# Attention and expert routing on one core: the second scores set 14 slots behind the first in place of 16

## Chip, cores and metric

The kernel runs on one core of a Trainium2 chip. The metric is the device time of one execution in microseconds. Three executions of the kernel before took 222.93, 223.42 and 226.29 us, so the median is 223.42 us. Lower is better.

## What is computed

The input `x` has 16 batches of 128 rows (features) and 256 columns (positions). Each batch passes through an attention layer in which queries, keys and values are the same projection, with a mask `cond`. Then come a router that picks one of 8 experts for each row, that expert's gated feed-forward, and an addition of `x`.

```python
q = xt @ Wq.T                                       # B=16, T=256, 8 heads of 16
scores = scale * einsum('bhqd,bhkd->bhqk', qh, qh)
logits = (scores * cmask + (1.0 - cmask) * NEG) * rmask
attn = softmax(logits, axis=-1)
ctx = einsum('bhqk,bhkd->bhqd', attn, qh)
out = transpose(ctx @ Wo.T)
logits = einsum('th,eh->te', out_rows, router_w)    # 2048 rows, 8 experts
expert, weight = top_idx[:, 0], softmax(top2)[:, 0]
result = x + weight * down[expert](silu(gate[expert](row)) * up[expert](row))
```

## The kernel before

All engines run written-out instruction lists that meet by semaphores. The first stage, up to about 150 us, is the attention with its routing; the second gathers rows by expert in 23 tiles and runs the feed-forward on them. The change touches the first stage alone.

**Slots and steps.** The lists of TensorE (L691 to L723), ScalarE (L873 to L896) and VectorE (L1186 to L1220) all walk the same double loop: step `s` from 0 to 19 (`STEPS = B + 4`), and in it slot `h` from 0 to 7, one slot for each head. In a slot of step `s` TensorE does the following.

- `scores_for_max(s, h)`, called the first scores below (L590): two products into bank `h % 2`. VectorE takes row maxima from the bank (`reduce_max`, L952). TensorE may write head n only when the maxima of head n-2 are done.
- `scores_for_exp(s - 2, h)`, the second scores (L601): the same product with three more rows, one for the mask and two that subtract the row maximum, into bank `2 + h % 2`. ScalarE takes the exponential from the bank (`exponential`, L820). Head n waits for the exponential of head n-2.
- Small work at fixed slots: `apply_probs` (L613, probabilities times values, 16 products, for half of the heads), `turn_products` (L625) with `normalize` on VectorE behind it, `turn_context` (L635), `project_out` (L646), and for batches to come `project_q` (L556) and `turn_values` (L566). The top of a slot's list is always the first scores, then the second.

**The way of the maxima.** When VectorE has reduced head 7 of batch b, GpSimd splits the maxima into two bf16 parts (`split_max`, L336), TensorE turns them at slot 1 of step b+1 (`turn_max`, L581), VectorE copies them to `max_rows` (`copy_max`, L959), and ScalarE issues a DMA at slot 2 (`write_max`, L850 to L853). It writes two rows of the batch's `stack` tensor. The second scores of head 0 wait for it (`max_in`, L604). In the kernel before these stand at slot 0 of step b+2.

**The other DMAs.** Each batch's `stack` is filled by 12 DMAs of 64 KB, six issued from SP and six from ScalarE's own list, of which two stand at slots 0 and 1, just ahead of `write_max`. There are five such tensors. SP's list (L536 to L549) also issues, in every step, loads of `x` and the mask, one load of expert weights (`load_experts`, L508, up to 352 KB), and in some steps `write_x` (512 KB) and `write_row` (530 KB).

**The end of the stage.** Behind the last first scores come the second scores of batches 14 and 15 alone, then what is left of the batches behind them, the early ranking (`rank_early`, `early_counts`, `early_places`), and the table that says which rows the first tiles gather (`table_early`, `early_tokens`). The two score functions are in the code printed here.

Of the kernel before, what the change touches and what calls it, by code (L numbers as in the profile page):

```python
# [17 lines left out]
NH = 8  # L18
DK = P // NH
KEPT = 8  # L20
PER_STACK = 3
AHEAD = 6

# [20 lines left out]
def adaln_ffn(nc, x, cond, wqT, woT, routerT, guT, dnT, out):  # L46
    B, D, T = x.shape
# [18 lines left out]
    NE = 13  # L66
# [7 lines left out]
    with ctx:  # L74
# [187 lines left out]
        STEPS = B + 4  # L262

        def there(b):
            return 0 <= b < B

        def write_of(b):

# [284 lines left out]
        def _(pe):  # L553
            t_ = nc.tensor

            def project_q(b):  # L556
                pe.wait_ge(x_in[b % NX], 16 * (b // NX + 1))
                if b == 0:
                    pe.wait_ge(wq_in, 16)
                elif b == 3:  # L560
                    pe.wait_ge(q_copied, q_count(1))
                elif b > 3:
                    pe.wait_ge(q_copied, q_count(b - 1))
                t_.matmul(q_home(b)[:, 0:T], wq_sb[:, :], x_sb[:, b % NX, :], start=True, stop=True).then_inc(q_done, 1)
# [36 lines left out]
            def scores_for_exp(b, h):  # L601
                k, n = b % NSTACK, NH * b + h
                if h == 0:
                    pe.wait_ge(max_in[b % 2], 16 * (b // 2 + 1))  # L604
                    pe.wait_ge(mask_in[k], 16 * (b // NSTACK + 1))
                if n >= 2:
                    pe.wait_ge(exp_done, n - 1)
                for q in range(NT):
                    mm = t_.matmul(bank[2 + h % 2][:, q * T:(q + 1) * T], stack[k][0:ROWS2, 0, h, q * P:(q + 1) * P],  # L609
                                   stack[k][0:ROWS2, 1, h, :], start=True, stop=True)  # L610
                mm.then_inc(s2_done, 1)

            def apply_probs(b, g):  # L613
                pe.wait_ge(exp_done, NH * b + HG * (g + 1))
                if g == 0:
                    pe.wait_ge(v_copied, b + 1)
                    if b > 0:
                        pe.wait_ge(pv_copied, b)
                for k in range(NT):
                    for c in range(HG):  # L620
                        mm = t_.matmul(bank[PV][c * VC:(c + 1) * VC, g * T:(g + 1) * T], v_sb[:, b % NV, k, HG * g + c, :],  # L621
                                       probs[:, HG * g + c, k, :], start=(k == 0), stop=(k == NT - 1))
                mm.then_inc(pv_done, 1)

            def turn_products(b):  # L625
                pe.wait_ge(pv_copied, b + 1)
                if b > 0:
                    pe.wait_ge(h_copied, b)
                for q in range(NT):
                    for g in range(NG):  # L630
                        mm = t_.transpose(bank[POST][:, (q * NG + g) * P:(q * NG + g + 1) * P],
                                          pv_sb[:, g, q * P:(q + 1) * P], ident[:, :])
                mm.then_inc(pvT_done, 1)
# [12 lines left out]
            def project_out(b):  # L646
                pe.wait_ge(cx_copied, b + 1)
                if b == 0:
                    pe.wait_ge(wo_in, 16)
                t_.matmul(bank[POST][:, 0:HL], wo_sb[:, :], cx_sb[:, :], start=True, stop=True).then_inc(h_done, 1)  # L650
# [16 lines left out]
            def table_early():  # L667
                pe.wait_ge(early_cols_made, 1)
                pe.wait_ge(lo_hot_made, HOT)
                pe.wait_ge(rest_hot_made, NE - HOT)  # L670
                for b in range(NE):
                    mm = t_.matmul(bank[1][:, 0:2 * ET], lo_hot[:, b, :], cols_e[:, b, :, :].rearrange("p a s -> p (a s)"),
                                   start=(b == 0), stop=(b == NE - 1))
                mm.then_inc(table_done, 1)
# [15 lines left out]

            for s in range(STEPS):  # L691
                for h in range(NH):
                    if there(s):
                        scores_for_max(s, h)
                    if there(s - 2):
                        scores_for_exp(s - 2, h)
                    elif s < 2:
                        keep_warm(2)
                    if h == 1 and there(s - 3):
                        apply_probs(s - 3, 1)  # L700
                    if h == 1 and there(s - 1):
                        turn_max(s - 1)
                    if h == 2:
                        if there(s + 3):
                            project_q(s + 3)
                        if s == B + 2:
                            table_early()
                    if h == 3 and s == B:
                        rank_early()
                    if h == 3 and there(s - 3):  # L710
                        turn_products(s - 3)
                        if s == B + 2:
                            keep_warm(3)
                    if h == 4 and there(s):
                        turn_values(s)
                    if h == 6 and there(s - 2):
                        apply_probs(s - 2, 0)
                    if h == 5 and there(s - 3):
                        turn_context(s - 3)
                        if s == B + 2:  # L720
                            keep_warm(2)
                    if h == 0 and there(s - 4):
                        project_out(s - 4)  # L723

            def expert_of(n):
                return pe.value_load(expert_i[0:1, n:n + 1], min_val=0, max_val=E - 1)
# [71 lines left out]
        def _(act):  # L798
# [73 lines left out]

            for s in range(STEPS):  # L873
                for h in range(NH):
                    if there(s - 2):
                        exponential(s - 2, h)
                    if h < 2 and s >= 1 and there(s + 1):
                        stack_part(act, s + 1, 1, h + 4)
                    if h == 1 and there(s - 4):
                        copy_hidden(s - 4)  # L880
                    if h == 1 and there(s - 3):
                        copy_products(s - 3)
                    if h == 2 and there(s + 3):
                        copy_q(s + 3)
                    if h == 2 and there(s - 1):
                        write_max(s - 1)
                    if h >= 4 and there(s + 2):
                        if h == 4:
                            need_parts(act, s + 2)
                        stack_part(act, s + 2, 1, h - 4)  # L890
                    if h == 5 and there(s - 4) and last_of_group(s - 4):
                        exp_gap(s - 4)
                    if h == 5 and there(s):
                        copy_v(s)
                    if h == 6 and there(s - 3):
                        copy_context(s - 3)  # L896

            def copy_got(n):
                act.wait_ge(g_turned, n + 1)
# [30 lines left out]
        def _(dve):  # L930
# [254 lines left out]

            for s in range(STEPS):  # L1186
                for h in range(NH):
                    if there(s):
                        reduce_max(s, h)
                    if h == 1 and there(s - 4):  # L1190
                        find_top(s - 4)
                        if s >= B:
                            find_gap(s - 4)
                            find_best(s - 4)
                            mark_best(s - 4)
                            if s - 4 >= NE:
                                add_tokens(s - 4)
                    if h == 1 and there(s - 1):
                        copy_max(s - 1)
                    if h == 2 and s == B + 1:  # L1200
                        early_low(0, 4)
                        early_high()
                    if h == 2 and s == B + 2:
                        early_tokens()
                    if h == 3 and there(s - 3):
                        normalize(s - 3)
                    if h == 4 and there(s - 4) and s < B:
                        find_best(s - 4)
                        if last_of_group(s - 4):
                            find_gap(s - 4)  # L1210
                            mark_best(s - 4)
                    if h == 4 and s == B:
                        early_counts()
                        early_places()
                    if h == 4 and s == B + 1:
                        early_low(4, HOT)
                        find_experts(0, ET, edge[0:1, 1:E + 1])
                        not_early()
                    if h == 7 and there(s - 4) and last_of_group(s - 4):
                        make_gate(s - 4)  # L1220

            def activate(n):
                dve.wait_ge(silu_done, n + 1)
# [53 lines left out]
```

## Time and profile before

| what | value |
|---|---|
| median of the runs shown | 223.42 us (222.93 to 226.29) |
| the profiled execution's own time | 223.85 us |
| its span, first to last instruction | 222.1 us |
| TensorE matmul busy | 207.8 us (94% of the span) |
| VectorE busy | 139.8 us (63%) |
| ScalarE busy | 133.2 us (60%) |
| GpSimd busy | 113.1 us (51%) |
| mean granted TensorE clock | 0.992 |

The profiled execution lies 0.43 us above the median, and its span 1.75 us below its own time. Busy shares are averages over two stages with different limits, and matmuls overlap one another, so their busy time is not their cost. The distance from one start to the next on TensorE is.

### The profile page before, as it was taken

What the parts mean: (1) busy time and instruction counts of PE and PEld (TensorE: products, weight loads), DVE (VectorE), ACT (ScalarE), POOL (GpSimd) and SP (SyncE); (2) the same over time, 40 slices, a digit from 0 to 9 for tenths busy, and PEclk for the clock granted to TensorE, in tenths of its full rate; (3) what the DMA queues carried; (4) which work ended last, traced back from release to release, by engine and by line L of the source; (5) the groups of instructions that cost most, each with busy time, mean ns of one, the idle gap of its engine ahead of it and who ended that gap; (6) DMA issues with size and microseconds to landing.
All of it is one profiled execution on the core that took longest, in us unless ns stands there. A gap on an engine that the chain in (4) does not pass through costs nothing.

```text
span 222.1 us, 5349 instructions
## 1 busy us (share of the span) xinstructions
PE 207.8 (94%) x1723; PEld 150.0 (68%) x1723; DVE 139.8 (63%) x376; ACT 133.2 (60%) x289; POOL 113.1 (51%) x203
## 2 busy tenths in 40 slices
PE   7997899999999999999999998988899999999970
PEld 5896767677667757766766774537677777777750
DVE  2877878787778868878877884664662233323330
ACT  2260378888788878888788887863533343434310
POOL 5674755475356546427500011305527777777752
PEclk9999999999999999999999999999999999999996
DMA  5786565859887799965896402002807655543210
GB/s 157 184 189 150 140 182 141 233 154 251 212 215 192 197 254 251 240 170 160 237 258 183 135 4 99 27 26 78 238 25 200 185 146 156 159 133 104 80 45 0
DMA packets 44843, 34.39 MB, mean 155 GB/s; under 512 B 6076, under 2 KB 42831, under 8 KB 44816
## 3 DMA queue, kind: packets, MB, share of 16 engines
q1 hardware_dynamic: 26752, 18.77, 31.8%
q10 hardware_dynamic: 15120, 7.04, 13.0%
q0 software_dynamic: 2944, 8.24, 12.9%
q8 instruction: 15, 0.25, 0.5%
q14 instruction: 12, 0.10, 0.1%
HBM read 16.91 MB, written 7.28 MB: 109 GB/s over the span
## 4 chain that ended last, share of the span: by engine, by line
PE 64%; DMA 8%; POOL 8%; issue 7%; SPq 5%; ACT 3%; DVE 2%; POOLq 1%; ACTq 1%
PE bank L743 12%; PE bank L621 10%; PE bank L609 8%; PE bank L597 8%; PE bank L762 5%; PE bank L764 4%; PE bank L579 3%; SPq L457 3%; PE bank L642 2%; PE bank L734 2%; PE bank L754 2%; DMA stack<-max_rows 2%; ACT probs L824 2%; PE bank L650 2%; DMA stack<-parts 2%
## 5 line engine op out<-in xcount | busy, mean ns | idle before, releaser
L956 DVE TENSOR_REDUCE row_max<-bank 128x2 f32<-128x512 f32 x128 | 84.6, 685 | 16.1 <-PE bank L597 15.4
L824 ACT ACTIVATE probs<-bank 128x512 f32<-128x512 f32 x128 | 75.7, 598 | 18.9 <-PE bank L609 15.4
L597 PE MATMUL bank<-stack 96*128 96x256 bf16 x256 | 49.3, 273 | 1.7 <-DMA stack<-parts 1.6
L609 PE MATMUL bank<-stack 99*128 99x256 bf16 x256 | 48.4, 272 | 0.5 <-DMA stack<-max_rows 0.2
L621 PE MATMUL bank<-probs,v_sb 128*32 128x256 f32 x512 | 34.3, 385 | 0.2 <-ACT probs L824 0.2
L597 PEld LDWEIGHTS bank<-stack 96*128 96x128 bf16 x256 | 21.7, 98 | 13.9 <-DVE row_max L956 6.3
L743 PE MATMUL bank<-gu_sb,gotT 128*128 x92 | 31.1, 460 | 0.0
L323 POOL TENSOR_TENSOR qm<-q_sb,cond_all 128x256 f32<-128x256 f32 x15 | 11.2, 746 | 36.8 <-ACT q_sb L809 36.8
L609 PEld LDWEIGHTS bank<-stack 99*128 99x128 bf16 x256 | 24.0, 97 | 6.9 <-ACT probs L824 3.4
L579 PE MATMUL bank<-ident 128*128 128x128 f32 x148 | 21.3, 286 | 1.8 <-POOL ident L307 1.6
L621 PEld LDWEIGHTS bank<-probs,v_sb 128*32 128x32 f32 x512 | 13.4, 109 | 12.7 <-issue 3.8
L579 PEld LDWEIGHTS bank<-ident 128*128 128x128 f32 x148 | 19.4, 202 | 2.6 <-POOL ident L307 1.6
L743 PEld LDWEIGHTS bank<-gu_sb,gotT 128*128 128x128 f32 x92 | 15.8, 190 | 4.9
L908 ACT ACTIVATE silu<-bank 128x176 f32<-128x176 f32 x23 | 7.3, 318 | 19.5 <-PE bank L743 19.5
L1227 DVE SCALAR_TENSOR_TENSOR act_sb<-silu,stack,bank 128x176 f32<-128x176 f32 x15 | 6.0, 397 | 19.7 <-ACT silu L908 19.7
L421 POOL DMA_INDIRECT out<-stack,put_i x15 | 14.9, 995 | 6.3 <-issue 3.7
L902 ACT COPY gotT<-bank 128x256 f32<-128x256 f32 x23 | 8.6, 373 | 14.9 <-PE bank L734 14.8
L412 POOL DMA_INDIRECT stack<-rows_dram,take_i x15 | 14.5, 969 | 4.6 <-issue 3.7
L412 POOL DMA_INDIRECT got<-rows_dram,take_i x8 | 7.9, 986 | 17.2 <-DVE take_i L1121 9.8
L762 PE MATMUL bank<-dn_sb,actT 128*128 x46 | 13.8, 382 | 0.0
L764 PE MATMUL bank<-dn_sb,actT 128*128 x46 | 13.7, 379 | 0.0
L343 POOL CAST max_parts<-row_max 128x16 bf16<-128x16 f32 x16 | 3.2, 197 | 20.3 <-DVE row_max L956 19.7
(160 smaller groups left out, 305.0 us busy)
## 6 DMA issues: line engine op xcount, KB each, us to landing
stack<-parts SPq DMA_DIRECT2D x96, 64.0 KB, 3.0
stack<-parts ACTq DMA_DIRECT2D x96, 64.0 KB, 3.1
gu_sb<-in_guT SPq DMA_DIRECT2D x8, 352.0 KB, 4.2
x_sb<-in_x SPq DMA_DIRECT2D x16, 128.0 KB, 3.8
rows_dram<-in_x SPq DMA_DIRECT2D x4, 512.0 KB, 5.1
rows_dram<-h_sb SPq DMA_DIRECT2D x3, 530.0 KB, 4.0
cond_all<-in_cond SPq DMA_DIRECT2D x12, 128.0 KB, 4.1
dn_sb<-in_dnT SPq DMA_DIRECT2D x4, 256.0 KB, 4.0
```

Of the source, the lines that this page charges most:

```text
L323: g.tensor_tensor(qm[:, k, :], q_sb[:, b % NQ, :], cond_all[:, b % NCOND, :], ALU.mult).then_inc(qm_made, 1)
L412: g.indirect_dma_start(home(n, 0, ROW), None, rows, bass.IndirectOffsetOnAxis(ap=take_i[:, n:n + 1], axis=0)).then_inc(got_in[n], 16)
L421: g.indirect_dma_start(out_rows, bass.IndirectOffsetOnAxis(ap=put_i[:, n:n + 1], axis=0), home(n, XROW, ROW), None, bounds_check=TOK - 1, ...
L579: t_.matmul(bank[3][:, 0:P], ident[:, :], ident[:, :], start=True, stop=True)
L597: mm = t_.matmul(bank[h % 2][:, q * T:(q + 1) * T], stack[k][0:ROWS, 0, h, q * P:(q + 1) * P], stack[k][0:ROWS, 1, h, :], start=True, stop ...
L609: mm = t_.matmul(bank[2 + h % 2][:, q * T:(q + 1) * T], stack[k][0:ROWS2, 0, h, q * P:(q + 1) * P], stack[k][0:ROWS2, 1, h, :], start=True ...
L621: mm = t_.matmul(bank[PV][c * VC:(c + 1) * VC, g * T:(g + 1) * T], v_sb[:, b % NV, k, HG * g + c, :], probs[:, HG * g + c, k, :], start=(k ...
L743: mm = t_.matmul(bank[1 + m2][:, 0:I2], gotT[:, m2, k, :], gu_sb[:, k, bass.ds(e, 1), :].rearrange("p a i -> p (a i)"), start=(k == 0), st ...
L762: t_.matmul(bank[4 + m2][:, 0:T], actT[:, m2, 0, :], dn_sb[:, bass.ds(e, 1), :].rearrange("p a t -> p (a t)"), start=True, stop=False)
L764: t_.matmul(bank[4 + m2][:, 0:T], actT[:, m2, 1, :], dn2_sb[:, bass.ds(e, 1), :].rearrange("p a t -> p (a t)"), start=False, stop=True).th ...
L824: a.activation(probs[:, h, :, :].rearrange("p k t -> p (k t)"), bank[2 + h % 2][:, 0:NT * T], ACT.Exp, scale=float(DK) ** -0.5).then_inc(e ...
L956: v.tensor_reduce(row_max[:, b % 2, h, :], bank[h % 2][:, 0:NT * T].rearrange("p (q k) -> p q k", q=NT), AX.X, ALU.max).then_inc(max_done, 1)
```

## The change

In every slot the new helper `after(s, h)` gives the step and slot two slots later, called `z` and `j`. All work from the second scores on is now placed by `z` and `j`; the first scores, `turn_max`, `project_q`, `turn_values`, `write_max`, `copy_q`, `copy_v` and the stacking DMAs stay by `s` and `h`. So the second scores of a batch begin at slot 6 of step b+1. The loops end two slots sooner. In slot 1, `turn_max` and `copy_max` now stand ahead of what they stood behind. The lists of SP and GpSimd are unchanged.

```diff
+SOONER = 2
+        def after(s, h):
+            return divmod(s * NH + h + SOONER, NH)
 # TensorE
             for s in range(STEPS):
                 for h in range(NH):
+                    z, j = after(s, h)
+                    if z == STEPS:
+                        break
                     if there(s):
                         scores_for_max(s, h)
-                    if there(s - 2):
-                        scores_for_exp(s - 2, h)
-                    elif s < 2:
+                    if there(z - 2):
+                        scores_for_exp(z - 2, j)
+                    elif z < 2:
                         keep_warm(2)
-                    if h == 1 and there(s - 3):
-                        apply_probs(s - 3, 1)
                     if h == 1 and there(s - 1):
                         turn_max(s - 1)
+                    if j == 1 and there(z - 3):
+                        apply_probs(z - 3, 1)
...
-                    if h == 3 and there(s - 3):
-                        turn_products(s - 3)
+                    if j == 3 and there(z - 3):
+                        turn_products(z - 3)
...
                     if h == 4 and there(s):
                         turn_values(s)
-                    if h == 6 and there(s - 2):
-                        apply_probs(s - 2, 0)
-                    if h == 5 and there(s - 3):
-                        turn_context(s - 3)
+                    if j == 6 and there(z - 2):
+                        apply_probs(z - 2, 0)
+                    if j == 5 and there(z - 3):
+                        turn_context(z - 3)
...
-                    if h == 0 and there(s - 4):
-                        project_out(s - 4)
+                    if j == 0 and there(z - 4):
+                        project_out(z - 4)
 # ScalarE
-                    if there(s - 2):
-                        exponential(s - 2, h)
+                    if there(z - 2):
+                        exponential(z - 2, j)
                     if h < 2 and s >= 1 and there(s + 1):
                         stack_part(act, s + 1, 1, h + 4)
-                    if h == 1 and there(s - 4):
-                        copy_hidden(s - 4)
-                    if h == 1 and there(s - 3):
-                        copy_products(s - 3)
+                    if j == 1 and there(z - 4):
+                        copy_hidden(z - 4)
+                    if j == 1 and there(z - 3):
+                        copy_products(z - 3)
                     if h == 2 and there(s + 3):
                         copy_q(s + 3)
                     if h == 2 and there(s - 1):
...
 # VectorE
                     if there(s):
                         reduce_max(s, h)
...
                     if h == 1 and there(s - 1):
                         copy_max(s - 1)
+                    if j == 1 and there(z - 4):
+                        find_top(z - 4)
...
-                    if h == 3 and there(s - 3):
-                        normalize(s - 3)
+                    if j == 3 and there(z - 3):
+                        normalize(z - 3)
```

## Rows read from the trace of the kernel before

**Rows 1.** Stretches: us, then busy us and instructions of each engine, granted clock, DMA share, GB/s.
```profile
19.87:25.92 6.05, 6.05 (x53) 5.72 (x54) 5.02 (x9) 0.75 (x2) 2.61 (x5) 1.00 0.46 115
25.92:32.55 6.63, 5.88 (x56) 3.60 (x54) 5.14 (x10) 4.61 (x9) 4.12 (x12) 1.00 0.71 195
...
95.62:103.43 7.81, 7.81 (x81) 5.54 (x79) 6.52 (x17) 6.63 (x14) 3.73 (x9) 1.00 0.62 161
...
134.05:140.97 6.92, 6.32 (x65) 3.38 (x63) 4.38 (x28) 5.67 (x12) 1.68 (x6) 1.00 0.23 80
```

**Rows 2.** TensorE in order of time, one step: start us, us, line, what, count.
```profile
97.04 1.07 PE L621 MATMUL bank<-probs,v_sb 128*32 128x256 f32 x16
98.04 0.23 PE L588 MATMUL bank<-ident_b,max_parts 128*128 128x128 bf16 x1
98.11 0.38 PE L597 MATMUL bank<-stack 96*128 96x256 bf16 x2
...
98.55 0.60 PE L564 MATMUL bank<-x_sb,wq_sb 128*128 128x256 f32 x2
98.98 0.38 PE L597 MATMUL bank<-stack 96*128 96x256 bf16 x2
...
99.42 0.60 PE L631 MATMUL bank<-ident,pv_sb 128*128 128x128 f32 x4
...
100.30 0.38 PE L572 MATMUL bank<-ident,q_sb 128*128 128x128 f32 x2
100.52 0.38 PE L597 MATMUL bank<-stack 96*128 96x256 bf16 x2
...
100.97 0.63 PE L642 MATMUL bank<-turn_rt,ctx_sb 128*128 128x136 f32 x4
...
101.98 1.07 PE L621 MATMUL bank<-probs,v_sb 128*32 128x256 f32 x16
...
103.65 0.38 PE L609 MATMUL bank<-stack 99*128 99x256 bf16 x2
```

**Rows 3.** ScalarE and its DMA queue in order of time, same step.
```profile
98.18 0.59 ACT L831 COPY pv_sb<-bank 128x512 f32<-128x512 f32 x1
98.75 0.60 ACT L824 ACTIVATE probs<-bank 128x512 f32<-128x512 f32 x1
99.19 0.67 ACTq L853 DMA_DIRECT2D stack<-max_rows  x1
```

**Rows 4.** VectorE in order of time, same step.
```profile
98.31 0.21 DVE L963 COPY max_rows<-bank 32x128 bf16<-32x128 bf16 x1
98.53 0.69 DVE L956 TENSOR_REDUCE row_max<-bank 128x2 f32<-128x512 f32 x1
...
100.06 0.26 DVE L970 RECIPROCAL rsum<-bank 128x16 f32<-128x16 f32 x1
100.36 0.42 DVE L972 TENSOR_TENSOR ctx_sb<-bank,rsum 128x256 f32<-128x256 f32 x1
```

**Rows 5.** Waits, longest first: engine, line, releaser, us in total, times, longest.
```profile
PEld bank L609 <- DMA stack<-max_rows: 0.5, 1, 0.5
```

**Rows 6.** Chain of waits, 75 to 80.25 us: start us, us, what.
```profile
75.37 4.78 DMA stack<-max_rows
```

**Rows 7.** TensorE in order of time around the same place.
```profile
79.62 0.38 PE L597 MATMUL bank<-stack 96*128 96x256 bf16 x2
80.20 0.39 PE L609 MATMUL bank<-stack 99*128 99x256 bf16 x2 [0.20 <-DMA stack<-max_rows]
```

**Rows 8.** DMA issues of 75 to 81 us: count, size of each, median us to landing.
```profile
rows_dram<-in_x SPq DMA_DIRECT2D x1, 512.0 KB, 5.2
...
stack<-parts ACTq DMA_DIRECT2D x5, 64.0 KB, 4.6
```

**Rows 9.** DMA issues of 51 to 56 us.
```profile
stack<-parts ACTq DMA_DIRECT2D x3, 64.0 KB, 3.8
```

**Rows 10.** DMA issues of 83 to 88 us.
```profile
stack<-parts ACTq DMA_DIRECT2D x3, 64.0 KB, 4.0
```

**Rows 11.** DMA issues of 99 to 104 us.
```profile
stack<-parts ACTq DMA_DIRECT2D x4, 64.0 KB, 2.2
```

**Rows 12.** All 192 stacking DMAs of the run.
```profile
DMA to landing us min/median/max: 2.0/3.1/5.5
```

More of the change, by code:

```diff
@@ L692, in _ @@
                 for h in range(NH):
+                    z, j = after(s, h)
+                    if z == STEPS:
+                        break
                     if there(s):
                         scores_for_max(s, h)
-                    if there(s - 2):
-                        scores_for_exp(s - 2, h)
-                    elif s < 2:
+                    if there(z - 2):
+                        scores_for_exp(z - 2, j)
+                    elif z < 2:
                         keep_warm(2)
-                    if h == 1 and there(s - 3):
-                        apply_probs(s - 3, 1)
                     if h == 1 and there(s - 1):
                         turn_max(s - 1)
[L703 to L708, printed above, removed]
+                    if j == 1 and there(z - 3):
+                        apply_probs(z - 3, 1)
+                    if h == 2 and there(s + 3):
+                        project_q(s + 3)
+                    if j == 2 and z == B + 2:
+                        table_early()
+                    if j == 3 and z == B:
                         rank_early()
-                    if h == 3 and there(s - 3):
-                        turn_products(s - 3)
-                        if s == B + 2:
+                    if j == 3 and there(z - 3):
+                        turn_products(z - 3)
+                        if z == B + 2:
                             keep_warm(3)
@@ L715, in _ @@
                         turn_values(s)
-                    if h == 6 and there(s - 2):
-                        apply_probs(s - 2, 0)
-                    if h == 5 and there(s - 3):
-                        turn_context(s - 3)
-                        if s == B + 2:
+                    if j == 6 and there(z - 2):
+                        apply_probs(z - 2, 0)
+                    if j == 5 and there(z - 3):
+                        turn_context(z - 3)
+                        if z == B + 2:
                             keep_warm(2)
-                    if h == 0 and there(s - 4):
-                        project_out(s - 4)
+                    if j == 0 and there(z - 4):
+                        project_out(z - 4)
             def expert_of(n):
@@ L874, in _ @@
                 for h in range(NH):
-                    if there(s - 2):
-                        exponential(s - 2, h)
+                    z, j = after(s, h)
+                    if z == STEPS:
+                        break
+                    if there(z - 2):
+                        exponential(z - 2, j)
                     if h < 2 and s >= 1 and there(s + 1):
                         stack_part(act, s + 1, 1, h + 4)
-                    if h == 1 and there(s - 4):
-                        copy_hidden(s - 4)
-                    if h == 1 and there(s - 3):
-                        copy_products(s - 3)
+                    if j == 1 and there(z - 4):
+                        copy_hidden(z - 4)
+                    if j == 1 and there(z - 3):
+                        copy_products(z - 3)
                     if h == 2 and there(s + 3):
@@ L890, in _ @@
                         stack_part(act, s + 2, 1, h - 4)
-                    if h == 5 and there(s - 4) and last_of_group(s - 4):
-                        exp_gap(s - 4)
+                    if j == 5 and there(z - 4) and last_of_group(z - 4):
+                        exp_gap(z - 4)
                     if h == 5 and there(s):
                         copy_v(s)
-                    if h == 6 and there(s - 3):
-                        copy_context(s - 3)
+                    if j == 6 and there(z - 3):
+                        copy_context(z - 3)
             def copy_got(n):
@@ L1187, in _ @@
                 for h in range(NH):
+                    z, j = after(s, h)
+                    if z == STEPS:
+                        break
                     if there(s):
                         reduce_max(s, h)
[L1190 to L1197, printed above, removed]
                     if h == 1 and there(s - 1):
                         copy_max(s - 1)
-                    if h == 2 and s == B + 1:
+                    if j == 1 and there(z - 4):
+                        find_top(z - 4)
+                        if z >= B:
+                            find_gap(z - 4)
+                            find_best(z - 4)
+                            mark_best(z - 4)
+                            if z - 4 >= NE:
+                                add_tokens(z - 4)
+                    if j == 2 and z == B + 1:
                         early_low(0, 4)
                         early_high()
-                    if h == 2 and s == B + 2:
+                    if j == 2 and z == B + 2:
                         early_tokens()
-                    if h == 3 and there(s - 3):
-                        normalize(s - 3)
[L1207 to L1212, printed above, removed]
+                    if j == 3 and there(z - 3):
+                        normalize(z - 3)
+                    if j == 4 and there(z - 4) and z < B:
+                        find_best(z - 4)
+                        if last_of_group(z - 4):
+                            find_gap(z - 4)
+                            mark_best(z - 4)
+                    if j == 4 and z == B:
                         early_counts()
                         early_places()
-                    if h == 4 and s == B + 1:
+                    if j == 4 and z == B + 1:
                         early_low(4, HOT)
@@ L1218, in _ @@
                         not_early()
-                    if h == 7 and there(s - 4) and last_of_group(s - 4):
-                        make_gate(s - 4)
+                    if j == 7 and there(z - 4) and last_of_group(z - 4):
+                        make_gate(z - 4)
             def activate(n):
```

## The prediction

> **What bounds the kernel now.** I cut the attention stage into its steps, from one head 0 of the first scores to the next, and read the engines' busy time in each. A step in the middle takes 7.81 us and TensorE is busy in all of it, VectorE in 6.52 and ScalarE in 6.63 [rows 1]. So TensorE's own list is the bound there, and a wait in front of TensorE adds its full length. At both ends it is otherwise. Step 1, with first scores alone, takes 6.05 us, and there TensorE fills itself with warming products. The step in which only second scores are left takes 6.92 us [rows 1]. Step 2, the first with both kinds of scores, takes 6.63.
>
> Next I read TensorE in order of time. Two products of scores cost 0.22 us from start to start, not the 0.38 of their row: L597 and L609 together are 0.44 a slot (98.11 to 98.55). Small work costs, again by starts: `turn_max` 0.07, `project_q` 0.43 (98.55 to 98.98), `turn_products` 0.44 (99.42 to 100.30 less one slot of scores), `turn_values` 0.22, `turn_context` 0.46, one `apply_probs` 1.00 with about 0.1 of lead (97.04 to 98.04, and 100.97 to 101.98 is `turn_context`, a slot and that lead) [rows 2].
>
> Last come the waits and the chain. The DMA of the row maxima is already at its edge: once it took 4.78 us from issue to landing [rows 6], and the second scores began 0.58 us behind the first in place of 0.22 [rows 7]; the weight load ahead of one of them waited 0.5 us [rows 5].
>
> **Part 1, two slots fewer.** Before, there are 16 slots with first scores alone, 112 with both, and 16 with second alone; after, 14, 114 and 14. What lies behind, by `z` and `j`, is unchanged, and so is the feed-forward. A slot costs 6.05/8 = 0.76, 7.81/8 = 0.98 and 6.92/8 = 0.87 us [rows 1]. The change is 2 x (0.98 - 0.76 - 0.87) = -1.3 us. If the two slots won at the start cost as little as a slot of step 2 (6.63/8 = 0.83), it is 2 x (0.83 - 0.76 - 0.87) = -1.6. If the drain is held by its chain over copies and normalizing as much as by slots, half of the 1.74 us there is lost and -0.4 is left. I take -1.2.
>
> **Part 2, another order in the step.** The sum of TensorE's work in a step is the same. Its spacing is not, since `turn_products` moves from slot 3 to 1, `turn_context` from 5 to 3, the two `apply_probs` from 1 and 6 to 7 and 4, `project_out` from 0 to 6. I count from the start of the `apply_probs` in slot 7. First scores then start at 1.00 (head 0), 1.44, 2.39 (after `turn_max` at 1.88 and `turn_products` at 1.95), 3.26 (after `project_q`), 4.16 (after `turn_context` at 3.70). VectorE starts a maximum 0.42 us behind the product (98.11 to 98.53), and takes about 0.66 for one [rows 2, 4]. Head 0 gets 1.42 to 2.08, head 1 to 2.74, `copy_max` 0.21 to 2.95, the reciprocal and the product 0.30 and 0.42 to 3.67 [rows 4], and head 2 starts at about 3.6 and ends at 4.28. `turn_context` wants its input at 3.70: just there. Head 4 wants the maxima of head 2 at 4.16: 0.12 late. What `find_top` in slot 7 adds to it is covered if GpSimd and ScalarE are on time and up to 0.4 if they are not. The bounds are nothing and 0.5 a step. I take 0.1, the value of the plain count, over 13 steps: +1.3 us.
>
> **Part 3, the maxima have less time.** `write_max` stays in slot 2 and its reader moves from slot 0 of the next step to slot 6. Before, the DMA is issued at 99.19 and read at 103.65, 4.46 us later [rows 2, 3]. After, ScalarE first copies the products, 1.14 us behind the start of `apply_probs` (97.04 to 98.18), which takes 0.57; two exponentials of 0.65 with their stacking DMAs follow, and the DMA goes out 0.44 behind the start of a third (98.75 to 99.19) [rows 2, 3]. That is 1.14 + 0.57 + 1.30 + 0.44 = 3.45. TensorE reaches the second scores of slot 6 at 1.00 + 0.44 (slot 0) + 0.95 (slot 1) + 0.87 (slot 2) + 0.90 (slot 3) + 1.76 (slot 4: scores, `turn_values`, `apply_probs`) + 0.44 (slot 5) + 0.22 = 6.58. The DMA has 3.13 us in place of 4.46.
>
> The trace gives the landing of this DMA only where someone waited. For the rest I take its neighbours, the stacking DMAs of the same queue. They take 2.2 us in a calm stretch [rows 11], 3.8, 4.6 and 4.0 in the three where SP issues large transfers beside them [rows 8 to 10], 3.1 in the median and 2.0 at least [rows 12]. Against 3.13 us the loaded three are late by 0.7, 1.5 and 0.9, together 3.1. With the DMA's own 4.78 for the middle one it is 3.2 us. The other ten steps have neighbours about the median, so some are late by a few tenths; I put 0.7 on them. Bounds: nothing, if small rows always land in 2.0 to 2.2 us at the new places; and 13 x 1.33 = 17 if every one landed just in time before, which rows 11 exclude for calm stretches. Sum +3.9, nearest to the loaded rows. Behind TensorE wait ScalarE's exponentials and, through the banks, VectorE: none of them makes up for it, as TensorE is the bound.
>
> The Trainium skill, DMA: Bandwidth & Descriptors, section Issuing engines are not separate DMA queues, says that DMAs from all issuing engines run on the same 16 engines and interleave; rows 8 agree, where an 8 KB transfer's neighbours on ScalarE's queue slow down with SP's 512 KB. That rule speaks against the change.
>
> SP's and GpSimd's lists are not edited. Five stack buffers come free two slots sooner, which nobody was waiting for. The four gates that SP waits for come about 2 us sooner too, at no gain, since the last of them lies under the drain. `turn_max` ahead of `apply_probs` costs nothing: that product has left the slot.
>
> **Sum.** -1.2 + 1.3 + 3.9 = +4.0 us. Against the profiled 223.85 that is 227.85; the median of the runs is 0.43 lower, so I predict 227.4.
>
> **Rivals.**
> *A, the forecast*, chance 0.50: waits for `max_rows` in three to eight steps, 225 to 230.5 us. Its middle lies 0.5 us under 227.9, and its upper half reaches further than its lower, so half of the chance, 0.25, is slower by over 2%.
> *B, the maxima land in time*, 0.27: the one mechanism on the other side. For it: the DMA is 8 KB, the calm neighbours take 2.2 us [rows 11], and every step's timing against SP's large transfers shifts by a microsecond, so the one bad meeting [rows 6] may go. It decides at 3.13 us: if all landings stay under it, the time is 223.4 - 1.2 = 222.2 with no cost of order, and 223.5 with the 1.3 of Part 2. Against it: three loaded stretches in the trace. By the same page of the Trainium skill, section Anatomy of one DMA, the fixed part of a DMA is about 2.0 us; by that estimate alone Part 3 would be nothing. The 4.78 us of rows 6 is the number here that it does not hold for.
> *C, the order costs more*, 0.13: ScalarE has its work bunched in slots 6 to 1 (copy of v, two exponentials, two copies), comes late to the products, and `normalize` and `turn_context` slip with it, 0.3 to 0.5 us in each of 13 steps on top of half the waits: 223.4 - 1.2 + 5.2 + 2.5 = 229.9, up to 233. For it: ScalarE's 6.63 of 7.81 us, and the 0.12 that the count already finds. Against: two banks on each side.
> *D, nothing to be seen*, 0.10: the stack's waits and the drain's chain swallow both signs, 223 to 224.5.
>
> **Numbers.** A measurement of this kernel can tell about 2% from no change, here 4.5 us, so the marks are 218.9 and 227.9. Slower: 0.25 from A and 0.13 from C, 0.38. Faster would need 4.5 us, and Part 1 has at most 1.6: 0.01, taken from B. Within 2%: 0.25 + 0.26 + 0.10 = 0.61. The range runs from B's lower end, 222.2, to the middle of C, 230.8.
>
> **What would show it.** In the profile after, the second scores (`scores_for_exp`) should wait for `stack<-max_rows` three to eight times, 3 to 5 us in total, in front of head 0 at slot 6, mostly between 50 and 115 us; no longer under 1 us in total as now. The DMA should be issued about 3.1 us ahead of its reader. Calm steps should take 7.8 to 8.0 us, and loaded ones 8.5 to 9.5. The drain from the last first scores to `table_early` should be 1 to 2 us shorter. I am wrong if the steps are 7.81 throughout (B), if calm steps exceed 8.1 (C), or if landings take more than 5 us since the stacking DMAs now go out only 0.65 + 0.44 = 1.1 us ahead of it in the same queue.

## The result and the profile after

Four executions of the changed kernel took 227.13 to 228.35 us, median 227.95. Against the runs of the kernel before the ratio is 1.0148, 95% interval 1.0095 to 1.0201, so it is slower by 3.3 us (1.2 either way). A fourth execution of the kernel before, 225.19 us, is in that ratio too; with it the median before is 224.31. On another chip the same kernel gave 1.0148 again (1.0082 to 1.0214). The forecast was 227.4 with a range of 222.2 to 230.8, a loss of 4.0 us. The total came out close, in part by luck: of its three terms one held in kind, the gain of the first was not there, the second was no cost, and another cost was not seen at all.

The profiled execution took 228.16 us, its span 226.3. The whole of the loss lies in the attention stage: `table_early`, near its end, starts at 149.86 us before and at 154.08 after, 4.2 us later, and the span is longer by 4.2 us. The stretches of four steps after, with the columns of rows 1:

```profile
24.92:32.70 7.78, 6.91 (x70) 3.93 (x70) 5.78 (x10) 5.29 (x11) 5.27 (x13) 1.00 0.75 189
57.43:66.04 8.61, 7.97 (x84) 5.52 (x80) 6.07 (x14) 6.63 (x13) 4.04 (x9) 1.00 0.73 190
92.28:100.08 7.80, 7.80 (x84) 5.54 (x80) 6.07 (x14) 6.37 (x13) 3.52 (x8) 1.00 0.49 130
100.08:109.12 9.04, 7.86 (x83) 5.61 (x80) 5.92 (x17) 7.08 (x16) 4.19 (x11) 1.00 0.70 195
```

Step 10 (third line) takes 7.80 us, as a step of [rows 1] did: the new spacing of the work costs nothing there. Step 6 (second) takes 0.8 us more, step 11 (fourth) 1.2 more, and step 2 (first) 7.78 in place of 6.63. TensorE is busy for about 7.9 us in the two long steps and idle for the rest.

The waits after; columns as in [rows 5], where PEld is TensorE's weight load:

```profile
PEld bank L614 <- DMA stack<-max_rows: 4.8, 7, 1.0
DVE h_sb L1034 <- POOL gap L362: 3.9, 2, 2.1
...
PE bank L614 <- DMA stack<-max_rows: 2.8, 5, 0.8
...
PE bank L602 <- DVE row_max L966: 1.7, 2, 1.2
```

The weight load of the second scores now waits for the maxima seven times, and in five of these the matrix itself stands idle. This is the forecast wait. The chain of waits around four of them, and TensorE in order of time at the third:

```profile
51.17 3.99 DMA stack<-max_rows
59.93 3.85 DMA stack<-max_rows
77.55 3.95 DMA stack<-max_rows
86.23 3.79 DMA stack<-max_rows
```
```profile
80.46 0.38 PE L602 MATMUL bank<-stack 96*128 96x256 bf16 x2
81.55 0.39 PE L614 MATMUL bank<-stack 99*128 99x256 bf16 x2 [0.71 <-DMA stack<-max_rows]
```

The second scores begin 1.09 us behind the first in place of 0.22. In step 11, ahead of the wait that is told below, the maxima are in time. The DMA goes out at 102.60 and is read at 105.67:

```profile
102.60 0.67 ACTq L860 DMA_DIRECT2D stack<-max_rows  x1
```
```profile
105.67 0.38 PE L614 MATMUL bank<-stack 99*128 99x256 bf16 x2
```

That is 3.07 us, where the prediction counted 3.13 and [rows 2, 3] had 4.46.

The other wait, VectorE for GpSimd's `gap`, was 0.8 us in all before:

```profile
DVE h_sb L1024 <- POOL gap L357: 0.8, 2, 0.4
```

Now it stands in steps 7 and 11. VectorE, GpSimd and TensorE in step 11, in order of time:

```profile
105.43 0.69 DVE L966 TENSOR_REDUCE row_max<-bank 128x2 f32<-128x512 f32 x1 [0.73 <-PE bank L602]
108.22 0.18 DVE L1034 RECIPROCAL h_sb<-gap 128x4 f32<-128x4 f32 x1 [2.09 <-POOL gap L362]
108.31 1.26 DVE L966 TENSOR_REDUCE row_max<-bank 128x2 f32<-128x512 f32 x2
```
```profile
103.41 0.73 POOL L328 TENSOR_TENSOR qm<-q_sb,cond_all 128x256 f32<-128x256 f32 x1 [3.19 <-ACT q_sb L816]
...
106.76 1.23 POOL L357 TENSOR_TENSOR earlier<-earlier,onehot 128x8 bf16<-128x8 bf16 x4
107.96 0.23 POOL L362 TENSOR_SCALAR gap<-gap_e 128x4 f32<-128x4 f32 x1
```
```profile
109.12 0.38 PE L602 MATMUL bank<-stack 96*128 96x256 bf16 x2 [1.18 <-DVE row_max L966]
```

The change moved `make_gate` from slot 7 to slot 5, where it waits for `add_gap` on GpSimd. That list was not moved: `add_gap` stands behind `make_parts`, which starts with `copy_q` in slot 2 and ends at about 106.8, and behind the group's four `add_tokens` (L357, 1.23 us). So VectorE stands for 2.09 us with two maxima queued behind the wait, and TensorE, which may not run more than two heads ahead, for 1.18 (0.55 in step 7). The third group meets no `make_parts` (there is no batch left to prepare), so this happens twice.

### The profile page after: what moved, and what is told of

Read it like the earlier page. It is cut to its first block, busy times and chain, and to the rows that moved or that the text cites. A ratio compares the mean times of both kernels' runs of the same rounds, so it can differ in the third digit from the quotient of the medians.

```text
span 226.3 us, 5333 instructions
## 1 busy us (share of the span) xinstructions
PE 208.0 (92%) x1715; PEld 148.5 (66%) x1715; DVE 138.4 (61%) x376; ACT 132.6 (59%) x289; POOL 112.8 (50%) x203
## 4 chain that ended last, share of the span: by engine, by line
PE 57%; DMA 12%; POOL 9%; issue 9%; ACT 5%; DVE 5%; POOLq 1%; SPq 0%; ACTq 0%
PE bank L750 12%; PE bank L626 9%; DMA stack<-max_rows 8%; PE bank L614 6%; PE bank L602 6%; PE bank L769 4%; PE bank L771 4%; ACT probs L831 3%; PE bank L584 3%; PE bank L647 2%; PE bank L761 2%; PE bank L741 2%; PE bank L655 2%; DMA x_sb<-in_x 2%; DMA got<-rows_dram,take_i 2%
## 5 line engine op out<-in xcount | busy, mean ns | idle before, releaser
L614 PEld LDWEIGHTS bank<-stack 99*128 99x128 bf16 x256 | 23.3, 97 | 11.1 <-DMA stack<-max_rows 4.8
L584 PE MATMUL bank<-ident 128*128 128x128 f32 x140 | 20.0, 287 | 1.9 <-POOL ident L312 1.6
L584 PEld LDWEIGHTS bank<-ident 128*128 128x128 f32 x140 | 18.2, 201 | 2.5 <-POOL ident L312 1.6
```

The source lines that it names most:

```text
L584: t_.matmul(bank[3][:, 0:P], ident[:, :], ident[:, :], start=True, stop=True)
```

## Experiments

Every ratio is to the kernel before on the same chip, with its 95% interval. The experiments ran on several chips, so medians of two of them are compared only after the median of the kernel before on the same chip is taken off: 223.53 us beside experiments 1 to 4, 223.66 beside 5 to 7, 223.81 beside 8 to 10, 224.48 beside 11.

**1. Nothing but the swap in slot 1.** `turn_max` and `copy_max` stay ahead of what they were put ahead of; all else is as before.
```diff
-SOONER = 2
+SOONER = 0
```


> The changed kernel with SOONER = 0: the second scores are 16 slots behind again, and only the places of turn_max and copy_max within slot 1 differ from the kernel before. Both theories (the wait for the maxima, and the new order of the step) expect the time of before, ratio 0.998 to 1.003. If it is slower by 0.5% or more, swapping turn_max with apply_probs costs something by itself, and Part 2 must be worked out again.


Measured: 224.03 us, 1.0018 (0.9984 to 1.0051). The swap costs nothing that can be told.

**2. The gate back at slot 7.**
```diff
-                    if j == 7 and there(z - 4) and last_of_group(z - 4):
-                        make_gate(z - 4)
+                    if h == 7 and s < B and there(s - 4) and last_of_group(s - 4):
+                        make_gate(s - 4)
+                    if j == 7 and z >= B and there(z - 4):
+                        make_gate(z - 4)
```


> The changed kernel with make_gate of the three groups of four batches back at slot 7 of its step, in place of slot 5. In the trace after, VectorE waits 3.9 us in two places for GpSimd's gap, which stands behind make_parts on GpSimd, and TensorE stands 1.18 us in one of them. If that wait is a cost of its own, this kernel is 1.5 to 2.5 us faster than the changed one (ratio to before 1.004 to 1.009). If what it takes is hidden by the wait for the maxima in the same step, under 0.7 us.


Measured: 226.97 us, 1.0167 (1.0114 to 1.0219). By itself this decides nothing: the interval holds the changed kernel's 1.0148 as well as a gain of 0.3%, less than was expected. In its trace VectorE's wait for `gap` is gone from the list of waits and step 11 takes 7.80 us. Experiments 3 and 5 measure the gate with the maxima out of the way. What the maxima cost without the gate's wait shows in this trace: TensorE stands idle for them in steps 5, 8 and 9, for 1.17, 0.94 and 0.45 us.

**3 and 4. No wait for the maxima, in the changed kernel and in the one before.** The same edit in both:
```diff
 def write_max(b):
-                act.wait_ge(max_copied, b + 1)
-                act.dma_start(stack[...][ROW_MAX:ROW_MAX + 2, 1, :, :], max_rows[:, k, :])...
+                act.wait_ge(zeros_made, 1)
+                act.dma_start(stack[...][ROW_MAX:ROW_MAX + 2, 1, :, :], no_max[:, :])...
-                    if h == 2 and there(s - 1):
-                        write_max(s - 1)
+                    if h == 2 and there(s):
+                        write_max(s)
```


> The changed kernel, but the DMA of the maxima writes a constant tile of zeros and is issued one step earlier, so the second scores never wait for it; the maxima are still made, turned and copied, but not subtracted. If the wait for the maxima is the main cost, this is 3 to 5 us faster than the changed kernel (ratio to before 0.992 to 1.002). If the spacing of the work in the step is the main cost, the steps stay at 8.5 us and it is under 1.5 us faster.

> The same edit in the kernel before: zeros in place of the maxima, written one step earlier. It is the other corner of the square with e3. The wait for the maxima is under 1 us there, so 0 to 1 us faster than before. The difference between e3 and this run is what the shift by two slots does with no wait for the maxima: by my parts 1 and 2 about 0, between -1.2 and +2 with the gate's wait.


Measured: the changed kernel 224.56 us, 1.0051 (1.0020 to 1.0082); the kernel before 222.88 us, 0.9958 (0.9925 to 0.9991). The wait is worth 1.0148 - 1.0051 = 0.0097, 2.2 us, in the changed kernel (2.6 us by the medians, 3.0 with the medians of experiment 5), and 0.0042, 0.9 us, before. So the wait is a real cost, but less than the 3 to 5 us expected. And 0.0093 is left between the two kernels with no maxima to wait for, 2.1 us, just above what was expected. Part of it may be chance: TensorE's idle time for the stacking DMAs (`stack<-parts`) is 2.3 us in the trace of experiment 3, and 0.7 and 2.1 us in two traces of the changed kernel. In the changed one the gate's wait stands as before:
```profile
DVE h_sb L1036 <- POOL gap L363: 3.8, 2, 2.1
...
PE bank L604 <- DVE row_max L968: 1.9, 2, 1.1
```

**5. Both taken away.** The edits of 2 and 3 together, and on the same chip the changed kernel once more.


> The changed kernel itself, so that the next three stand beside it on one chip. Expected at a ratio of 1.010 to 1.020 to before, 226 to 228 us, with 5 to 8 waits for the maxima in its trace.

> The changed kernel with both suspected waits taken away: zeros in place of the maxima, written one step earlier, and make_gate of the three groups back at slot 7. What is left of the change is two slots fewer and the other order of the step. If the two waits are all of the loss, it is 1 to 2 us faster than the kernel before (ratio 0.990 to 0.997), as Part 1 says. If the order costs about 0.1 us in each step, it is level with before (0.997 to 1.002). If the order costs 0.3 us or more in each step, it stays above before (over 1.004).


Measured: the changed kernel 227.70 us, 1.0148 (1.0082 to 1.0214); with both edits 223.03 us, 0.9978 (0.9947 to 1.0010). From experiment 3 to this the gate alone takes 1.0051 - 0.9978 = 0.0073, 1.6 us, and the intervals do not meet. That is the cost of the moved `make_gate` where no maxima are waited for. In the traces steps 7 and 11 take 9.0 us in experiment 3 and 7.80 here, and the steps behind them 8.05 in place of 7.99 and 7.80, 2.7 us in all. The size of each of the two costs depends on the order in which they are taken away: with the wait for the maxima still there the later gate gave no gain (experiment 2, 1.0167 against 1.0148), and from experiment 2 to this the maxima alone are worth 0.0189, 4.2 us. What is left is level with the kernel before, and not faster than that kernel without its maxima (0.9958). Stretches of step 2 and step 11 of this run:

```profile
24.12:32.82 8.70, 6.92 (x69) 4.13 (x69) 5.78 (x10) 5.95 (x12) 5.89 (x16) 1.00 0.68 157
95.01:102.81 7.80, 7.80 (x87) 5.59 (x79) 6.73 (x16) 6.61 (x15) 4.06 (x10) 1.00 0.58 154
```

Step 11 is back at 7.80 with a group of four in it, so the order costs nothing in such a step. Step 2 takes 8.70 us with TensorE busy for 6.92. Of that, 0.88 us is a wait of the next step's first scores for the stacking DMAs:

```profile
32.83 0.39 PE L604 MATMUL bank<-stack 96*128 96x256 bf16 x2 [0.88 <-DMA stack<-parts]
```

**6 and 7. The expert weights loaded late, in the changed kernel and in the one before.**
```diff
-                if 0 <= s - 2 < N_EXPERT_DMAS:
-                    load_experts(s - 2)
+                if s == 14:
+                    for i in range(N_EXPERT_DMAS):
+                        load_experts(i)
```


> The changed kernel with the 14 loads of expert weights moved in SP's list from steps 2 to 15, one each, to step 14, all together. They then run while the last batches need no stacking. If the maxima come late because these loads fill the DMA engines beside them, the waits for the maxima fall from about seven to three or fewer, and it is 2 to 4 us faster than the changed kernel. If the maxima are late because the stacking DMAs go out just ahead of them in the same queue, the waits stay, and it gains under 1 us. The second stage may wait for the weights if they land after 152 us; that would show as a wait of TensorE ahead of L750.

> The kernel before with the same move of the loads. There the maxima have 4.46 us and little to gain: 0.5 to 1.5 us faster than before (two steps of 8.15 and 8.19 become 7.81, and the odd wait for the maxima goes). The difference between f3 and this is what the shift by two slots is worth with the loads out of the way: about 0 by my parts, below 0 if the maxima then always land in time.


Measured: 230.87 us, 1.0302 (1.0246 to 1.0358), and 225.95 us, 1.0098 (1.0060 to 1.0135). As a repair it failed, for the very reason it was to show. In the middle nearly all waits went: the list has two in place of seven, one of 0.9 us in step 5 and the one below. But SP, freed of the loads, reached its step 14 while TensorE was in step 13, and issued all 14 in a row from 118.55 us on, beside the maxima of batch 13. From SP's issues, the chain of waits and TensorE in order of time, in the changed kernel with this edit:

```profile
118.55 6.41 SPq L516 DMA_DIRECT2D gu_sb<-in_guT  x8
```
```profile
125.40 6.44 DMA stack<-max_rows
```
```profile
131.89 0.61 PE L615 MATMUL bank<-stack 99*128 99x256 bf16 x2 [3.17 <-DMA stack<-max_rows]
```

And the stacking DMAs on the same queue as the maxima, issued from 85 to 90 us, and from 120 to 132 us:

```profile
stack<-parts ACTq DMA_DIRECT2D x3, 64.0 KB, 2.3
```
```profile
stack<-parts ACTq DMA_DIRECT2D x5, 64.0 KB, 6.2
```

The DMAs that go ahead of the maxima in their own queue are the same in both stretches. SP's transfers are what differs. So it is these that make the maxima late, and the rival, that their own queue does it, falls.

**8. Fifteen slots.**
```diff
-SOONER = 2
+SOONER = 1
```


> The changed kernel with SOONER = 1: the second scores begin in slot 7 of the next step, 15 slots behind. By the same count as in the prediction the DMA of the maxima has 3.8 us there, against 3.1 with two slots and 4.5 with none. Landings in the changed kernel took 3.3 to 4.0 us in the loaded steps. If the time that the maxima have is what counts, the waits almost go (under 1 us of TensorE in all) and half of the two-slot gain stays: ratio 0.996 to 1.004. If any shift of the order costs, it lies halfway, 1.006 to 1.009.


Measured: 224.59 us, 1.0039 (1.0006 to 1.0072). In step 11, which has no wait for the maxima, the DMA goes out at 99.02 and is read at 103.11:
```profile
99.02 0.68 ACTq L860 DMA_DIRECT2D stack<-max_rows  x1
```
```profile
103.11 0.38 PE L614 MATMUL bank<-stack 99*128 99x256 bf16 x2
```
That is 4.09 us, 0.3 more than counted. Two waits for the maxima are left:
```profile
PEld bank L614 <- DMA stack<-max_rows: 1.6, 2, 0.8
PE bank L614 <- DMA stack<-max_rows: 1.0, 2, 0.6
```
With 4.46, 4.09 and 3.07 us for the DMA the second scores wait before their weight load for 0.5, 1.6 and 4.8 us. From one trace each, the wait over the whole run grows by about 3 us for each microsecond taken from that time.

**9 and 10. SP holds its large transfers until the maxima have landed.** Experiment 9 is the changed kernel with the gate of experiment 2 and this edit, 10 the kernel before with this edit alone.
```diff
+                if 2 <= s < B:
+                    sp.wait_ge(max_in[s % 2], 16 * (s // 2 + 1))
                 if s % 4 == 3 and there(s - 3):
                     write_x(s - 3)
                 if 0 <= s - 2 < N_EXPERT_DMAS:
                     load_experts(s - 2)
```


> The changed kernel with make_gate of the groups back at slot 7, and with a wait in SP's list: before it issues write_x and the expert weights of its step s it waits until the maxima of batch s have landed. The large transfers then never run beside that DMA. If they are what delays it, its landings fall to 2.0 to 2.5 us in all steps, no wait for the maxima is left after the first two batches, and the time is that of the kernel without maxima and with the later gate: ratio 0.994 to 1.002. If SP falls behind with the stacking DMAs because of the wait, TensorE waits for stack<-parts instead, and it is over 1.005.

> The kernel before with the same wait in SP's list. It frees the maxima of their one or two waits, under 1 us, so 0 to 1 us faster than before (ratio 0.995 to 1.000) unless SP falls behind. Against g2 it says whether the shift by two slots is worth its 1.2 us once nothing delays the maxima.


Measured: 224.55 us, 1.0022 (0.9989 to 1.0055), and 224.11 us, 1.0027 (0.9993 to 1.0061). In the changed kernel SP's wait is worth 1.0167 - 1.0022 = 0.0145, 3.2 us, against experiment 2 (the intervals do not meet), with every byte still written. Both repairs together are worth 1.0148 - 1.0022 = 0.0126, 2.8 us. It isn't perfect: SP waits for batch s only, and the stacking DMAs and the loads of `x` still run beside the DMA; two waits for the maxima are left (1.4 us before the weight loads). In the kernel before it gives nothing: there was 0.9 us to win, and TensorE waits 2.1 us for `stack<-parts`, with 1.6 us in the trace of the kernel before.

**11. Fifteen slots with both repairs.** SOONER = 1, the gate of experiment 2, SP's wait of experiment 9.


> SOONER = 1 with make_gate of the groups at slot 7 and SP's wait for the landed maxima ahead of its large transfers: 15 slots behind, with every wait that the runs found taken away. If those waits were all that the shift cost, half of Part 1's 1.2 us is left as a gain: ratio 0.994 to 0.999, the first version that could beat the kernel before. If SP's wait costs as much in late stacking DMAs as it spares, as in the kernel before with it (1.0027), it is 0.999 to 1.004.


Measured: 222.65 us, 0.9940 (0.9907 to 0.9972). It beats both kernels, the one before by 1.3 us and the changed one by 0.0208, 4.7 us. It gained more than the half of Part 1's term that it was built on, and which of its three parts pays for it was not separated.

## Why the prediction was right, and where it was not

**The bound.** Right. Steps without a wait take 7.81 us before and 7.80 after, and every wait of TensorE shows as a longer step: 8.61 in step 6, 9.04 in step 11.

**Part 1, two slots fewer, -1.2 us.** This step failed: it brought about nothing. The end did its share and more. From the last first scores to `table_early` it is 16.26 us before and 15.18 after:

```profile
133.60 0.39 PE L597 MATMUL bank<-stack 96*128 96x256 bf16 x2
149.86 0.48 PE L672 MATMUL bank<-cols_e,lo_hot 128*128 128x12 bf16 x13
```
```profile
138.90 0.38 PE L602 MATMUL bank<-stack 96*128 96x256 bf16 x2
154.08 0.48 PE L677 MATMUL bank<-cols_e,lo_hot 128*128 128x12 bf16 x13
```

Step 15 up to the same point is 0.8 shorter, as its last `apply_probs` falls behind it. That is 1.88 us in all. Two other places took it back.

- The start. The term allowed 2 x (0.98 - 0.76) = 0.44 us more for steps 1 and 2. Together they take 12.68 us before and 13.76 (5.98 + 7.78) after, and in the median 13.25 in the five traces with 16 slots (before, experiments 1, 4, 7 and 10) and 14.46 in the seven with 14 (after, once more in experiment 5, and 2, 3, 5, 6 and 9): 1.2 more. The prediction priced a slot won there at 0.98 us, or at 0.83 from a step 2 that held one `apply_probs` fewer. That product now falls into step 2, where TensorE's work rises from 5.88 to 6.91 us, and `turn_max` still waits 0.78 us for GpSimd's first `split_max` (0.73 before). In six of the seven traces with 14 slots, and in three of the five with 16, the first scores of step 3 then wait for their stacking DMAs, 0.3 to 1.6 us.
- Steps 13 and 14, which have no `project_q`. They take 7.75 and 7.76 us after and 7.47 each where nothing disturbs them in the old order (step 14 before, both in experiment 4): 0.6 more. Step 13 of the kernel before is 7.87.

So the traces add up to -1.88 + 1.2 + 0.6 = -0.1 us, and by the ratios experiment 5 is 0.0020 above experiment 4. Of these the traces show the sizes; no run takes one of them away alone, and why steps 13 and 14 are longer stays open.

**Part 2, the order of the step, +1.3 us.** The mechanism that it names costs nothing in the full steps: they are 7.80 us in experiment 5 where 7.81 + 0.1 was forecast. (By its own figures VectorE comes free for head 2 at 3.67, not at about 3.6, so the count gives 0.17 and not 0.12 late; the trace shows neither.) What the step left out is the wait that moved: the working followed TensorE's small products but not `make_gate`, whose input comes from GpSimd's list, which did not move. The prediction said of the gates that they come sooner "at no gain"; in truth one engine's wait was put 2 us ahead of another's work. It costs 1.6 us (experiments 3 and 5), about what Part 2 had put down: that is luck, as the cause is another.

**Part 3, the maxima have less time, +3.9 us.** Right in mechanism, place, and time left (3.07 us measured, 3.13 counted). The waits are seven where three to eight were forecast, and go with SP's transfers (experiments 6, 8, 9). The size is less certain. By experiment 3 the wait costs 2.2 us in the changed kernel, of which the kernel before already had 0.9, so the change adds 0.0055, 1.2 us; by experiments 2 and 5 it is 4.2 less 0.9, 3.3 us. The trace of the changed kernel stands nearer the upper figure: its four steps with the longest waits (5, 6, 8 and 9) take 3.6 us more than four of 7.80, of which 0.25 is the gate's, and the one such step before (9) 0.4 more than 7.81. So 3.9 was high, by between 0.6 and 2.7 us. The four landings in these steps, 3.79 to 3.99 us, are late by 0.7 to 0.9 us each against 3.07, together 3.3, where the loaded stretches were counted at 3.2; of the 0.7 us put on the other ten steps TensorE's idle time shows 0.19, in step 7. The 64 KB neighbours served as a bound for what an 8 KB DMA does. They can run above it: between 77 and 82 us after, their median is 4.8 us and the DMA of the maxima takes 3.95.

**The rule weighed against it.** The Trainium skill, DMA: Bandwidth & Descriptors, section Issuing engines are not separate DMA queues, has DMAs of all engines interleave on the same 16. Experiments 6 and 9 bear this out: 3.2 us go when SP's large transfers stay away, and 6.44 us pass before the 8 KB have landed when 14 of them run beside. The fixed 2.0 us of the same page's section Anatomy of one DMA is given there for DMAs that GpSimd issues, and this one is issued by ScalarE. In size it agrees with the shortest landing of [rows 12], 2.0 us, and with the 2.3 us of the calm stretch in experiment 6, both of 64 KB DMAs; no run shows the DMA of the maxima by itself in a calm stretch.

**Rivals.** B (the maxima land in time) is what experiments 5 and 9 build by hand, and they give 0.998 and 1.002, not the 222.2 us of its lower end, because Part 1 is missing. C (an order that costs 0.3 to 0.5 us in each step) fell: the steps are 7.80. It had ScalarE as the late one; the late one was GpSimd, and twice only. D fell with the interval.

**The sum.** On the way over experiment 3, by ratios: the maxima 1.2 us, the gate 1.6, the rest 0.5, together 3.3. Forecast: 3.9, 1.3 and -1.2. What was counted too high there (Part 3 by 2.7, the order by 1.3) and what was missed (the gate's 1.6, and 1.7 between Part 1's gain and the rest) nearly cancelled. On the way over experiment 2 the maxima are 3.3, the gate -0.4, which is nothing that can be told from zero, and the rest 0.5. The total is known better than its split, and on either way the good agreement of the total is in part luck.

## What to carry to other kernels

When work is moved by slots in several in-order lists, write down for each moved wait which list makes its input, and whether that list moved as well: a wait that arrives before its unmoved producer stops everything behind it. A small DMA on the critical path should be given the time that it takes beside the transfers of its worst stretch (here 3.8 to 4.0 us for 8 KB), and its slack should be spent only after the large transfers have been kept out of its way. Taking two slots off a pipeline wins at its end only what its start does not take back.

## What the hardware showed beside this

In experiment 6, in the changed kernel, step 14 took 13.02 us, 5.3 more than the 7.76 of the trace after, while TensorE's wait for the maxima is 3.17. Stretches of 2 us of that run, with the columns of rows 1:

```profile
126.00:128.00 2.00, 2.00 (x26) 1.14 (x25) 1.40 (x5) 1.46 (x3) 0.00 (x0) 1.00 1.09 337
128.00:130.00 2.00, 0.72 (x6) 0.39 (x4) 1.29 (x2) 0.86 (x2) 0.00 (x0) 1.00 1.11 325
130.00:132.00 2.00, 0.11 (x1) 0.12 (x2) 0.00 (x0) 0.00 (x0) 0.00 (x0) 0.69 1.08 343
132.00:134.00 2.00, 2.00 (x8) 1.17 (x7) 0.16 (x1) 0.60 (x1) 0.00 (x0) 0.50 1.11 337
134.00:136.00 2.00, 2.00 (x18) 0.60 (x16) 0.70 (x2) 0.87 (x2) 0.42 (x2) 0.50 1.14 190
136.00:138.00 2.00, 2.00 (x16) 1.53 (x13) 1.17 (x2) 1.34 (x3) 0.00 (x0) 0.61 0.87 220
138.00:140.00 2.00, 2.00 (x18) 1.60 (x17) 1.95 (x10) 1.53 (x3) 0.00 (x0) 1.00 0.16 44
```

TensorE fell idle at about 128.7 us (the last scores ahead of the wait start at 128.34 and take 0.38), and while it waited its granted clock dropped from 1.00 to 0.50, from 2.4 to 1.2 GHz. It stayed there after the work came back, until between 136 and 138 us. An `apply_probs` in that time takes 1.94 us instead of 1.07:

```profile
134.16 1.94 PE L627 MATMUL bank<-probs,v_sb 128*32 128x256 f32 x16
```

So one long wait is paid more than once. The waits of about 1 us in the changed kernel did not do that: its granted clock is 1.00 in all the stretches shown.
